# A graph transformer's MLP: bias from a matmul with rows of ones, relu split straight from PSUM

## The edit

The first bias leaves ScalarE's instruction and becomes a matmul of `b1` (rows 0 and 32 hold its halves) with `ones`, ahead of the twelve matmuls of each up tile. `hid` is gone: ScalarE writes relu of PSUM straight to the high half, and VectorE computes max(PSUM, 0) minus that. A PSUM bank is given back after VectorE's instruction, where before it was after ScalarE's first. `b1` is loaded and split in each block at attention step 22 of 40, as `bv` is. `ones` becomes 512 wide.

```diff
-LOADS_STEP = {1: "m20", 4: "m21", 7: "m10", 10: "m11", 13: "cond2"}
+LOADS_STEP = {1: "m20", 4: "m21", 7: "m10", 10: "m11", 13: "cond2", 22: "b1"}
...
-        ones = sb("ones", [64, P], F16)
+        b1 = sb("b1", [64, D], F16)
+        ones = sb("ones", [64, D], F16)
...
-                elif name == "bv":
+                elif name in ("bv", "b1"):
                     for r in (0, 32):
-                        sp.dma_start(stage[r:r + 1, 0:D], io["bv"][bass.ds(b, 1), :]).then_inc(stage_in, 32)
+                        sp.dma_start(stage[r:r + 1, 0:D], io[name][bass.ds(b, 1), :]).then_inc(stage_in, 32)
...
# ScalarE, up tile
-                        if k >= 2:
-                            act.wait_ge(hid_lo, b * 3 * KD + k - 1)
                         act.wait_ge(up_done, b * 3 * KD + k + 1)
-                        act.activation(hid[:, k % 2, 0:w], up_bank[k % 2][:, 0:w], ACT.Relu,
-                                       bias=bcol[:, 2 * KD + j:2 * KD + j + 1]).then_inc(relu_done, 1)
-                        act.wait_ge(relu_done, b * 3 * KD + k + 1)
-                        act.activation(v[:, 0, (c % 2) * KD + j, 0:w], hid[:, k % 2, 0:w], ACT.Copy).then_inc(hid_hi, 1)
+                        act.activation(v[:, 0, (c % 2) * KD + j, 0:w], up_bank[k % 2][:, 0:w], ACT.Relu).then_inc(hid_hi, 1)
...
# VectorE, up tile
-                        dve.tensor_tensor(v[:, 1, slot, 0:w], hid[:, k % 2, 0:w], v[:, 0, slot, 0:w],
-                                          ALU.subtract).then_inc(hid_lo, 1)
+                        dve.scalar_tensor_tensor(v[:, 1, slot, 0:w], up_bank[k % 2][:, 0:w], 0.0, v[:, 0, slot, 0:w],
+                                                 ALU.max, ALU.subtract).then_inc(hid_lo, 1)
...
# TensorE, up tile
                         if k >= 2:
-                            pe.wait_ge(relu_done, b * 3 * KD + k - 1)
+                            pe.wait_ge(hid_lo, b * 3 * KD + k - 1)
+                        if k == 0:
+                            pe.wait_ge(stage_lo, loads_before(b) + names.index("b1") + 1)
+                        pe.matmul(up_bank[k % 2][:, 0:hi - lo], b1[:, j * P:(j + 1) * P], ones[:, 0:hi - lo], start=True, stop=False)
                         split_matmuls(pe, up_bank[k % 2][:, 0:hi - lo],
                                       [(w_1[:, 0, i, j * P:(j + 1) * P], w_1[:, 1, i, j * P:(j + 1) * P]) for i in range(KD)],
-                                      [(yT[:, 0, i, lo:hi], yT[:, 1, i, lo:hi]) for i in range(KD)]).then_inc(up_done, 1)
+                                      [(yT[:, 0, i, lo:hi], yT[:, 1, i, lo:hi]) for i in range(KD)],
+                                      start=False).then_inc(up_done, 1)
```

More of the change, by code:

```diff
@@ L818, in transformer @@
         x_in = wide.rearrange("p (t d) -> p t d", t=NT)
-        hid = qk[:].rearrange("p a b c -> p (a b c)").bitcast(F32)[:, 0:2 * 512].rearrange("p (a c) -> p a c", a=2)
         psA, psB, ps6, ps7 = ps("psA", 3 * 512), ps("psB", 3 * 512), ps("ps6", 512), ps("ps7", 512)
@@ L844, in transformer @@
             sem(n) for n in ("values_done", "oT_hi", "oT_lo", "out_done", "out_added", "bo_added"))
-        up_done, relu_done, hid_hi, hid_lo, down_done, down_added, b2_added = (
-            sem(n) for n in ("up_done", "relu_done", "hid_hi", "hid_lo", "down_done", "down_added", "b2_added"))
+        up_done, hid_hi, hid_lo, down_done, down_added, b2_added = (
+            sem(n) for n in ("up_done", "hid_hi", "hid_lo", "down_done", "down_added", "b2_added"))
         final_sum, final_bn, final_stats, final_rstd, final_done = (
@@ L855, in halves_of @@
                 return stage[:], w, stage[64:P, :], w[64:P, :], w[64:P, :]
-            if name == "bv":
-                return stage[0:64, 0:D], bv[:], stage[32:64, 0:D], bv[32:64, :], bv[32:64, :]
+            if name in ("bv", "b1"):
+                w = bv if name == "bv" else b1
+                return stage[0:64, 0:D], w[:], stage[32:64, 0:D], w[32:64, :], w[32:64, :]
             w = {"q": w_q, "k": w_k, "m1": w_1, "m2": w_2}[name[:-1]]
@@ L870, in scale_of @@
         def scale_of(name):
-            return 1.0 if name[0:2] in ("co", "bv") else WS
+            return 1.0 if name[0:2] in ("co", "bv", "b1") else WS
         def late_halves(j):
@@ L1377, in second_half @@
                             dve.wait_ge(bcols_scaled, 1)
-                            dve.wait_ge(relu_done, count)
+                            dve.wait_ge(hid_lo, count)
                             dve.tensor_copy(bcol[:].unsqueeze(1), bcols[:, bass.ds(b + 1, 1), :]).then_inc(bcol_set, 1)
@@ L1666, in arrays @@
         "bias_cols": np.ascontiguousarray(np.concatenate([cols(a[b + n]) for n in ("bq", "bk", "m_b1")], axis=2)),
-        "bv": a[b + "bv"], "bo": a[b + "bo"], "b2": a[b + "m_b2"],
+        "bv": a[b + "bv"], "b1": a[b + "m_b1"], "bo": a[b + "bo"], "b2": a[b + "m_b2"],
     }
```

## The computation

```python
for i in range(NUM_BLOCKS):                      # 4
    y = _cond_layer_norm(x, cond, s1_w[i], s1_b[i], b1_w[i], b1_b[i])
    y = _sparse_attention(y, src, dst, wq[i], bq[i], wk[i], bk[i], wv[i], bv[i], wo[i], bo[i])
    x = x + y
    y = _cond_layer_norm(x, cond, s2_w[i], s2_b[i], b2_w[i], b2_b[i])
    y = jax.nn.relu(y @ m_w1[i] + m_b1[i]) @ m_w2[i] + m_b2[i]     # 512 -> 512 -> 512
    x = x + y
```

## Baseline

| | |
|---|---|
| median of 3 runs | 1849.18 us (1848.26 to 1852.2) |
| profiled execution | 1851.82 us, span 1850.0 us |
| TensorE (PE) busy | 1627.1 us, 88% |
| VectorE (DVE) busy | 1177.5 us, 64% |
| ScalarE (ACT) busy | 831.8 us, 45% |
| 764 to 780 us, up tiles: PE busy | 16.00 of 16.00 us |
| 780 to 823 us, up and down tiles: PE busy | 40.60 of 43.00 us |
| 500 to 760 us, attention of a block: PE busy | 239.03 of 260.00 us |

### Profiler output for the unedited kernel

How to read it: one execution, slowest core, us unless ns; L and a number is a source line. 1 busy time by engine, 2 the same in 40 slices (tenths; PEclk the granted TensorE clock), 3 DMA queues, 4 the chain that set the end, 5 groups by cost and what they waited for, 6 DMA issues and landing times.

```text
span 1850.0 us, 30086 instructions
## 1 busy us (share of the span) xinstructions
PE 1627.1 (88%) x9608; PEld 915.0 (49%) x9609; DVE 1177.5 (64%) x2562; ACT 831.8 (45%) x1118; POOL 714.0 (39%) x614
## 2 busy tenths in 40 slices
PE   0899998995799998899999979999998999999887
PEld 0244443442345565554556545455555454556553
DVE  7787878874746557655575675556556564654664
ACT  2311111112555556445565554465555445555542
POOL 4002111112444456415354462544446344444642
PEclk7899999998799999999999999999998999999998
DMA  5000000000447788202796650177667104768721
GB/s 173 23 1 0 0 0 0 0 0 13 153 94 138 133 150 151 78 1 61 135 165 114 134 130 7 29 137 145 113 122 147 52 1 96 143 117 136 130 76 50
DMA packets 450852, 155.00 MB, mean 84 GB/s; under 512 B 423312, under 2 KB 434314, under 8 KB 450710
## 3 DMA queue, kind: packets, MB, share of 16 engines
q1 hardware_dynamic: 449746, 151.76, 40.8%
q10 hardware_dynamic: 964, 1.51, 0.3%
HBM read 43.18 MB, written 5.18 MB: 26 GB/s over the span
## 4 chain that ended last, share of the span: by engine, by line
PE 50%; issue 9%; DVE 6%; ACT 5%; DMA 2%; SPq 1%; POOL 1%; DVEq 0%; ACTq 0%; POOLq 0%
PE ps L1511 8%; PE ps L64 5%; PE psB L1491 5%; PE ps L66 5%; PE ps L65 5%; PE psA L64 3%; PE psA L65 3%; PE psA L66 3%; PE psB L64 2%; PE psB L66 2%; PE psB L65 2%; PE psA L1491 2%; ACT pr L1127 2%; PE ps L1525 1%; DVE oT L1311 1%
## 5 line engine op out<-in xcount | busy, mean ns | idle before, releaser
L1008 POOL TENSOR_TENSOR p<-pr,p 128x1280 f16<-128x1280 f32 x160 | 420.2, 2626 | 467.6 <-ACT p L1134 447.8
L393 DVE TENSOR_SCALAR oh_src<-iota,ids 128x1250 f16<-128x1250 f16 x352 | 191.4, 544 | 70.2 <-PE p_cnt L573 33.3
L573 PE MATMUL p_cnt<-oh_src,oh_dst 128*128 128x512 f16 (+1 forms) x1056 | 210.3, 343 | 27.4 <-DVE oh_dst L395 27.3
L1134 ACT ACTIVATE p<-pr 128x1280 f16<-128x1280 f32 x160 | 203.0, 1269 | 8.0 <-DMA pT<-p 0.2
L1511 PE MATMUL ps<-pT,v 128*128 128x256 f16 (+3 forms) x1600 | 190.2, 276 | 0.0
L1511 PEld LDWEIGHTS ps<-pT,v 128*128 128x128 f16 (+1 forms) x1600 | 159.7, 100 | 37.0 <-issue 4.4
L1289 DVE CUSTOM_DVE_ANT_0 psB<-psB,edges 128x1250 f32<-128x1250 f32 (+1 forms) x80 | 117.3, 1467 | 91.3 <-PE psB L1491 91.1
L1127 ACT ACTIVATE pr<-psA,small 128x1250 f32<-128x1250 f32 x80 | 104.1, 1302 | 152.1 <-DVE small L1289 152.1
L573 PEld LDWEIGHTS p_cnt<-oh_src,oh_dst 128*128 128x128 f16 x1056 | 86.9, 98 | 148.0 <-DVE oh_dst L395 87.8
L1127 ACT ACTIVATE pr<-psB,small 128x1250 f32<-128x1250 f32 (+1 forms) x80 | 103.9, 1299 | 99.4 <-DVE small L1289 99.4
L1289 DVE CUSTOM_DVE_ANT_0 psA<-psA,edges 128x1250 f32<-128x1250 f32 x80 | 116.9, 1461 | 45.0 <-PE psA L1491 44.6
(11 more groups left out here) (259 smaller groups left out, 3485.7 us busy)
## 6 DMA issues: line engine op xcount, KB each, us to landing
wstage<-in_m_w SPq DMA_DIRECT2D x16, 512.0 KB
pT<-p SPq DMA_TRANSPOSE x320, 3.5
wstage<-in_w_cond SPq DMA_DIRECT2D x8, 512.0 KB
pT<-in_wv SPq DMA_DIRECT2D x32, 128.0 KB, 2.4
pT<-in_wo SPq DMA_DIRECT2D x32, 128.0 KB, 2.6
wstage<-in_wq SPq DMA_DIRECT2D x6, 512.0 KB
wstage<-in_wk SPq DMA_DIRECT2D x6, 512.0 KB
x_scratch<-x SPq DMA_DIRECT2D x1, 2560.0 KB, 8.8
```

The lines of the kernel that those rows point to most:

```text
L393: dve.tensor_scalar(oh_src[:, slot, :], iota[:], ids[:, 0, bass.ds(i * SLOTS + slot, 1)], None, ALU.is_equal)
L573: last = pe.matmul(p_cnt[:, a:b], oh_dst[:, slot, :], oh_src[:, slot, a:b], start=False, stop=False)
L1008: pool.tensor_tensor(p16[:, n % 2, 1, :], pr[:, n % 2, :], p16[:, n % 2, 0, :], ALU.subtract).then_inc(p16_lo, 1)
L1134: act.activation(p16[:, n % 2, 0, :], pr[:, n % 2, :], ACT.Copy).then_inc(p16_hi, 1)
```

## Forecast, written ahead of the run

The prediction took TensorE to bound the MLP. Added matmuls of 8.1 us, less 4.7 us of waits, plus 0.8 us for the load, made it 4.2 us longer: 1853.2 us, range 1848.5 to 1858.0.

## On the chip

Run time went up by 0.79%.

The changed kernel takes 1864.63 us (median of 4; 1863.59 to 1865.27) against 1849.38 us: ratio 1.0079, 95% interval 1.0067 to 1.0091, or about 14.6 us (12.4 to 16.8). The profiled execution took 1865.27 us with a span of 1863.4 us, 13.4 us longer than before.

The account below looks back on a forecast made before the run.

Parts of the forecast that it names:

- Where it acts: In each block's MLP, TensorE sets the pace; ScalarE's removed first pass counts only where TensorE waits for it.
- The price of the added matmul: Before each up tile in the MLP: 0.22 us wide, 0.095 us narrow on TensorE, 8.1 us in four blocks.
- The relu split: In the MLP, ScalarE's removed first pass shortens TensorE's waits behind one wide and one narrow tile: 4.7 us in all.
- No new wait from the later return of the banks: In the MLP, PSUM banks come free later, but another tile's twelve matmuls, 2.6 us, keep TensorE busy meanwhile.
- The load: In each block's attention, the extra bias load sometimes holds up TensorE through VectorE: 0.2 us a block, 0.8 in all.
- The other side: Load hidden in attention, both MLP waits closed wholly: 2.4 us a block, 9.6 us, giving 1847.7 us; chance of faster 0.07.

## Review

### Why the direction was right and the size was not

**The main cause.** The kernel became 0.79% slower (interval 0.67 to 0.91%) because the added bias matmuls cost TensorE 3.9 us in a block's MLP, of which 2.08 us come from their height of 64 rows in a stream of matmuls with 128, while the relu split gave back only 0.93 us. Each change between 64 and 128 rows, into the bias matmul and out of it, lengthens the step between two starts from 0.22 to 0.31 us (0.10 to 0.20 us with 226 columns); in the trace the weights behind such a change aren't loaded ahead. With the same matmul made 128 rows high, upper rows zero, the kernel took 1853.47 us, 0.13% (0.04 to 0.23) over the kernel before; with the bias matmul left out, 1847.59 us, 0.16% (0.06 to 0.25) under it. In a block's MLP:

| first block, first up matmul to last down matmul | us | step |
|---|---|---|
| kernel before | 66.23 | |
| relu split alone, no bias | 65.30 | -0.93 |
| with a bias matmul of 128 rows | 67.12 | +1.82 |
| with it at 64 rows (the change) | 69.20 | +2.08 |
| with it twice at 64 rows | 71.20 | +2.00 |

The third block gives the same difference of 2.97 us; four times that is 11.9 us. The spans differ by 13.4 us, as the second block has 1.67 us more from a stretch at the lower clock. The fourth comes to 2.97 us by other terms: an estimated 0.8 us from more time at the lower clock, and waits that shrink by more than in the other blocks. Whether the change caused these stretches isn't shown.

The Trainium skill's page "TensorEngine Tiling (Array Packing)", section "Tiling Modes", Key Properties, says: "Changing tiling mode (not just tile) drains the TensorE". The trace agrees in that the step is 0.31 us where 0.22 us is usual, on both sides, if the 64-row matmul counts as another mode, which the trace does not say. It shows no complete drain: by the records, whose ends are modelled, the matmul ahead of a bias matmul runs from 799.92 to 800.30 us, and the bias matmul starts at 800.23.

**Where it acts.** The prediction said that TensorE sets the pace of the MLP, so that matmuls added there are paid and ScalarE's time counts only where TensorE waits. Right: ScalarE lost 27.3 us of work over the kernel and the time rose. The direction was no luck either: at 128 rows, where the bias matmul follows at the forecast distance, the kernel is still 0.13% slower, about 2.4 us, where 4.2 were forecast.

**The price of the added matmul: the step that failed.** The prediction had each bias matmul follow at the usual 0.22 us (0.095 us narrow, scaled by columns), 8.1 us in four blocks. It cost 0.42 and 0.30 us: 8 x 0.42 + 4 x 0.30 = 4.6 us a block, 18.2 us in four. Net of the waits that shrank with it, the first block lost 3.9 us to it, as the table has it. The like matmul of the value projection was cited for its duration, 0.387 us, and a duration says nothing of the distance to its neighbours. The price stood in the same trace. Timeline of the kernel before, 514.2 to 515.5 us:

```profile
514.39 0.38 PE L65 MATMUL ps<-w_v,yT 128*128 128x512 f16 x1
...
514.60 0.38 PE L66 MATMUL ps<-w_v,yT 128*128 128x512 f16 x1
514.91 0.09 PEld L1432 LDWEIGHTS ps<-bv,ones 64*128 64x128 f16 x1 [0.42 <-issue]
514.91 0.39 PE L1432 MATMUL ps<-bv,ones 64*128 64x512 f16 x1
515.23 0.10 PEld L64 LDWEIGHTS ps<-w_v,yT 128*128 128x128 f16 x1 [0.23 <-issue]
515.23 0.39 PE L64 MATMUL ps<-w_v,yT 128*128 128x512 f16 x1
...
515.46 0.38 PE L65 MATMUL ps<-w_v,yT 128*128 128x512 f16 x1
```

Starts 0.31 and 0.32 us apart around the 64-row matmul, 0.21 to 0.23 elsewhere. With these the sum would have been 18.2 - 4.7 + 0.8 = 14.3 us, against 14.6 measured. That it comes so close is luck: for matmuls and split together it has 18.2 - 4.7 = 13.5 us, where four times the first block's difference gives 11.9, and it has nothing for some 2.5 us (1.67 and an estimated 0.8) that two blocks lost to the lower clock. (The forecast time is also 0.2 us below its own sum: 1849.2 + 4.2 = 1853.4 us.)

**The relu split.** Forecast as a gain of 1.2 us a block, 4.7 in all. The two down tiles' waits of the first block, 2.4 us, were down to 0.9 us in the changed kernel. With neither bias matmul nor load the kernel took 1846.30 us, 0.28% (0.14 to 0.42) less than before, about 5 us. That this total fits is partly luck: the first three blocks' MLPs gained about 0.93 us each, and the fourth 2.84 us, an estimated 2.4 us of it from less time at the lower clock.

**No new wait from the later return of the banks.** Not quite. Without the bias matmul a new wait of 0.2 us for a bank appears in the first block, and the step there grows from 0.10 to 0.41 us, which is why the gain was 0.93 and not 1.2 us; in the changed kernel, whose up tiles are longer, it doesn't appear. In the fourth block TensorE waited for a bank already before, 3.0 us; without the bias matmul it waits 4.0 us, in the changed kernel 2.6 us.

**The load.** Given 0.8 us. With and without it, the kernel without bias matmul took 1847.59 and 1846.30 us, with spans of 1844.5 and 1844.0 us. These runs tell its price apart neither from zero nor from the 0.8 us.

**The other side.** That the waits would close wholly and make the kernel faster needed cheap matmuls; at 4.6 us a block for them, the 2.4 us of waits in each of the first three blocks could not have paid even if all had gone. The fourth block, counted as one like the others, held more: waits of 5.7 us for banks and halves before, 3.6 us in the changed kernel.

### To carry to other kernels

Price an added matmul by the distance between starts around one of its own shape, not by its duration, and look whether its weights are loaded ahead. A contraction of 64 rows in the middle of a stream of matmuls with 128 was cheaper padded with zero rows to 128 (here 1853.47 instead of 1864.63 us, 2.08 us in a block at the full clock); the second of two in a row added 0.22 to 0.23 us with 512 columns, so grouping them should help too, which no run here tried with useful work. To take a pass off an engine that isn't the bottleneck is worth at most what the bottleneck waited for it, here 2.4 us in each of the first three blocks, and whatever pays for it is bounded by that.

### What the runs showed that was not expected

A change between 64 and 128 rows costs 0.09 to 0.10 us on each side, with 512 columns as with 226, so beside a narrow matmul it is as long as the matmul's own step. The height alone costs nothing: the second of two 64-row matmuls follows at 0.23 us. And not every height does it. In the run with a bias matmul of 128 rows, transposes of 98 rows stand among matmuls of 128:

```profile
778.65 0.21 PE L1417 MATMUL psB<-cond,wc 128*128 128x98 f16 x1
778.70 0.27 PE L1418 MATMUL psB<-ident,pr 98*128 98x98 f32 x1
778.80 0.38 PE L1586 MATMUL psB<-ones,b 128*128 128x512 f16 x1
```

Their steps are 0.05 us into the 98-row matmul and 0.10 us out of it, and around transposes of 128 rows with 128 columns 0.06 and 0.12 us: no such price.

The busy time does not show the price either: TensorE was busy 71.12 of 72.00 us between 763 and 835 us in the changed kernel, since a matmul's 0.38 us by the records covers a step of 0.31 us as well as one of 0.22 us.
